# Block 0 of a fused attention and feed-forward kernel: gate rows and second modulation one phase earlier, next block's inputs between VectorE's turns, two more weight residues on GpSimd

## The chip, the cores and the metric

The kernel runs on one core of one Trainium2 chip. Its time is the device time of one execution in microseconds (us); several executions are made, and their median counts. Lower is better.

## What is computed

The input `x` is 2 batches of 4096 tokens with 512 channels. Two sub-layers follow one another, each with a modulated layer norm ahead of it and a gate behind it. Cut to what matters here:

```python
mod = (silu(c) @ wmod).reshape(2, 6, 1, 512)          # c: 2 x 512
sa, ca, ga, sb, cb, gb = (mod[:, q] for q in range(6))
ga, gb = (sign(g) * maximum(abs(g), 0.25) for g in (ga, gb))
h = layernorm(x) * (1 + ca) + sa
lin = lambda mix, W: (h + (prev(h) - h) * mix) @ W.T   # prev: one token back
r, alpha, g = sigmoid(lin(x_r, W_r)), sigmoid(lin(x_a, W_a)), sigmoid(lin(x_g, W_g))
decay, k, v = exp(-softplus(lin(x_w, W_w))), tanh(lin(x_k, W_k)), lin(x_v, W_v)
state[t] = state[t-1] * decay[t] + (alpha * k * v)[t]
mixed = r * state
x = x + ga * ((groupnorm16(mixed) * gn_w + gn_b) * g @ W_out.T + b_out)
h = layernorm(x) * (1 + cb) + sb
x = x + gb * (relu(h @ W1 + b1) @ W2 + b2)
```

## The kernel before, in words

The program has two parts one after the other, `attention` and `feed_forward`. The change touches `attention` alone, and there mostly what happens in its first block. The 8192 tokens are cut into 16 blocks of 512 (`TOK`); block 0 and the last one are written out, the 14 between run in a loop on each engine. Each engine has its own instruction stream and the streams meet at semaphores.

**Products.** Every fp32 product is made of three TensorE products (`split_product`, lines 61 to 63): each operand is split into a rounded part (`hi`, type fp32r) and the residue (`lo`). For a weight `w_hi[m]` is made by ScalarE (`split_hi(m)`, line 94) and the residue `w_lo[m]`, 128 x 2048, by one subtraction (`split_lo(m)`, line 100). Before the change VectorE makes residues 2 and 4, and GpSimd 0, 1, 3, 5 and `NP` (6, the output weight). GpSimd's order in block 0 is `split_lo(3)`, `layer_norm_rstd(1)`, `split_lo(5)`, `split_lo(NP)`.

**Pieces.** There are six projections m = 0 to 5 in the order w, k, a, v, r, g. The input of each is a mix of the block and the block shifted by one token, made in four chunks of 128 channels: piece n = 4m + c. A piece takes four steps: ScalarE scales the shifted rows (`scale_prev`, line 534), VectorE adds the rest (`mix_piece`, line 779), ScalarE rounds it (`hi_piece`, line 542), VectorE takes the residue (`lo_piece`, line 784). `piece(i, n)` on VectorE is `mix_piece(n + 1)` followed by `lo_piece(n)`. The ring of rounded pieces has four places (`HI_RING`), so `hi_piece(n)` waits until TensorE has used piece n - 4; that of the mixed rows has three. TensorE takes a piece with `project(i, m, k)`: 12 matmuls, three for each of four output columns. The outputs go round six PSUM banks, so a column waits until the column six before it has been taken out, by ScalarE (`out_of_psum`, line 572), or for v by VectorE (`use_v`, line 802).

**The block's other work.** VectorE multiplies (`use_a`, `use_v`), scans along the tokens (`scan`), multiplies by r (`use_r`), turns the result in 32 x 32 squares (`turn`, line 829) and takes group means and variances (`group_sum`, `group_center`, `group_variance`). The input of block i + 1 is normalised and turned meanwhile: `turn_rows` on VectorE writes 32 x 32 squares into the tile `turned`, and 16 DMAs on SyncE's queue (`exchange_rows`, line 351) carry them into `xt`. `turn(i, 0)` writes into `turned` too, so it waits until those 16 have landed (`rows_in`), and so does ScalarE's `modulated(i + 1)` (line 601), which makes `hT`, from which the pieces of block i + 1 come.

**What is special in block 0.** Four times 2 x 512 rows of `silu(c) @ wmod` are needed beside the projections. `gate_rows` (line 134, 8 matmuls in the trace at each call) gives ga and, at its second call, gb; its part of wmod lies in the tile `g_sig`. `modulate(1)` (line 107) gives cb and sb; ScalarE copies their rows (`rows_out(1)`, line 582), TensorE turns them into columns (`turn_modulation(1)`, line 116) and VectorE keeps them (`take_modulation(1)`, line 127). `gate_out` (lines 143 to 154) is six VectorE instructions on 2 x 512 rows: a copy from PSUM and five that read the tile `o_stage`; the first raises `gate_step`. Their results are stored to HBM by SyncE. The PSUM rows are shared, so `modulate(1)` waits for the first copy of the first `gate_out` (`gate_step` 1). Before the change the order on TensorE is: w, k, gate rows, a, `modulate(1)`, v, r, `turn_modulation(1)`, second gate rows, g. The second `gate_out` stands on VectorE ahead of piece 20, the first piece of g. On SyncE the store of the second gate stands ahead of `exchange_rows(1)`, and the DMA of wmod's last part ahead of both waits for the first gate rows, which free that tile.

Of the kernel before, what the change touches and what calls it, by code (L numbers as in the profile page):

```python
# [27 lines left out]
KC = D // P  # L28
# [14 lines left out]
NP = len(PROJ)  # L43
# [113 lines left out]
def attention(nc, x, o_out, gate_dram, mixes, w_proj, w_out, b_out, gn, cT_in, wmod, w1_view, silu,  # L157
# [13 lines left out]
    with ExitStack() as ctx:  # L171
# [153 lines left out]
        def _(sp):  # L325
# [43 lines left out]
            load_weight(2)  # L369
            load_weight(3)  # L370
            sp.dma_start(bias[:], b_out.partition_broadcast(batches)).then_inc(bias_in, 16)
# [3 lines left out]
            sp.wait_ge(mod_done, 2)  # L375
            load_wmod("scale", 4)
            load_wmod("shift", 3)
            load_weight(NP)
            sp.wait_ge(gate_rows_done, 1)
            load_wmod("gate", 5)  # L380
            sp.wait_ge(gate_step, GATE_STEPS)
# [28 lines left out]
        def _(pe):  # L410
# [71 lines left out]
            def body(i, before, after):  # L482
                first = not before
                for m in range(2):
                    for k in range(KC):
                        project(i, m, k)
                if first:
                    pe.wait_ge(wmod_in["gate"], 16)
                    pe.wait_ge(h_ready, KC)
                    gate_rows(pe, mod_rows[0], wmod_tile["gate"], silu, gate_rows_done)  # L490
                for k in range(KC):
                    project(i, 2, k)
                if first:
                    pe.wait_ge(gate_step, 1)
                    modulate(1)
                for m in (3, 4):
                    for k in range(KC):
                        project(i, m, k)
                if before:
                    output(i - 1)  # L500
                else:
                    turn_modulation(1)
                    pe.wait_ge(wmod_in["gate"], 32)
                    gate_rows(pe, mod_rows[1], wmod_tile["gate"], silu, gate_rows_done)
                for k in range(KC):
                    project(i, 5, k)
# [18 lines left out]
        def _(act):  # L525
# [105 lines left out]
            def body(i, before, after):  # L631
# [19 lines left out]
                if before:  # L651
                    group_affine(j, 3)
                else:
                    split_hi(4)
                for n in range(12, 15):
                    if after:
                        layer_norm(i + 1, n - 12)
                    pieces(i, n, n + 1)
# [5 lines left out]
                if first:  # L664
                    split_hi(5)
                    rows_out(1)
# [23 lines left out]
                if before:  # L690
                    copy_output(j, 3)
                group_square(i, 0)
                group_square(i, 1)
                if after:
                    hi_piece(i + 1, 1)
                    scale_prev(i + 1, 3)
                    hi_piece(i + 1, 2)
                    scale_prev(i + 1, 4)
                out_of_psum(i, 5, (0, 1))
# [3 lines left out]
                out_of_psum(i, 5, (2, 3))  # L703
                group_square(i, 2)
                if first:
                    split_hi(NP)
                    act.wait_ge(gates_out, 48)
# [28 lines left out]
        def _(dve):  # L736
            def split_lo(m):
                weight_lo(dve, w_hi_set, m, w_raw[:, m], w_hi[:, m], w_lo[:, m], w_ready[m])

# [147 lines left out]
            def body(i, before, after):  # L887
# [21 lines left out]
                if first:  # L909
                    split_lo(2)  # L910
                for c in range(KC):
                    piece(i, 8 + c)
                    if before:
                        turn_back(j, c)
                        if c < KC - 1:
                            group_scale(j, c + 1)
                        else:
                            gate_y(j, 0)
                if first:
                    dve.wait_ge(gate_rows_done, 1)  # L920
                    dve.wait_ge(bias_in, 16)
                    gate_out(dve, gate, gate_raw, bias[:], mod_rows[0], gate_step, 0)
# [6 lines left out]
                if first:  # L929
                    split_lo(4)  # L930
# [11 lines left out]
                if first:  # L942
                    take_modulation(1)
                    dve.wait_ge(gate_rows_done, 2)
                    dve.wait_ge(gates_out, 32)
                    gate_out(dve, gate, gate_raw, bias[:], mod_rows[1], gate_step, GATE_STEPS)
# [8 lines left out]
                for c in range(KC):  # L955
                    if c >= 2:
                        scan(i, c)
                    use_r(i, c)
                    turn(i, c, EXCHANGE * (i + 1) if after else 0)
                    if c > 0:  # L960
                        group_sum(i, c - 1)
# [3 lines left out]
                if after:  # L965
                    mix_piece(i + 1, 0)
                group_center(i, 0)
                group_sum(i, 3)
                if after:
                    piece(i + 1, 0)  # L970
                group_center(i, 1)
                group_variance(i, 0)
                if after:
                    piece(i + 1, 1)
# [48 lines left out]
        def _(pool):  # L1023
# [23 lines left out]
            def body(i, before, after):  # L1047
                if before:
                    for c in range(KC):
                        group_rstd(i - 1, c)  # L1050
                else:
                    split_lo(3)
                if after:
                    layer_norm_rstd(i + 1)
                if not before:
                    split_lo(5)
                    split_lo(NP)
# [481 lines left out]
```

## Time and profile before

| | |
|---|---|
| median of 3 executions | 2748.41 us (2747.69 to 2748.85) |
| the profiled execution, its own time | 2747.4 us |
| span of that execution, first to last instruction | 2745.3 us |
| TensorE busy | 2662.1 us, 97% of the span, 11616 matmuls |
| VectorE busy | 1827.9 us, 67% |
| ScalarE busy | 1115.4 us, 41% |
| GpSimd busy | 721.7 us, 26% |
| granted TensorE clock, mean | 0.984 |

The engines are PE (TensorE), DVE (VectorE), ACT (ScalarE), POOL (GpSimd) and SP (SyncE, whose rows are DMA issues, written SPq). Times of a timeline count from the start of the span. A row of the timeline gives start, duration, engine, line, operation, output and inputs, the number of instructions merged in it and, in brackets, how long the engine stood idle before it and what ended that. Durations overlap: an instruction on PE, DVE or ACT starts before the one ahead of it has written its last element, so a chain is counted from start to start. The granted clock is 1.00 at the upper of its two levels (2.4 GHz) and half of that at the lower (1.2 GHz).

### The profile page before, as it was taken

The numbers are of one execution on the slowest core, as the hardware profiler recorded it, in microseconds if no ns is written. First come the engines' busy times: TensorE is split into PE (matmuls) and PEld (weight loads), VectorE is DVE, ScalarE is ACT, GpSimd is POOL, SyncE is SP. The second block draws the span as 40 slices with busy tenths as digits, with TensorE's granted clock in tenths as the row PEclk, the third lists the DMA queues.
The fourth block names the chain that finished last, engine by engine and source line by source line (L and its number), as shares of the span: only waits on it lengthen the run. The fifth ranks groups of instructions, "written<-read, shape, count | busy, mean of one in ns | idle before, by whom it ended". The sixth has DMA issues, their size and how long they took to land.

```text
span 2745.3 us, 35324 instructions
## 1 busy us (share of the span) xinstructions
PE 2662.1 (97%) x11616; PEld 2180.3 (79%) x11616; DVE 1827.9 (67%) x2976; ACT 1115.4 (41%) x1823; POOL 721.7 (26%) x519
## 2 busy tenths in 40 slices
PE   7799999999999999996799999999999999999998
PEld 4478888888888888885588888888888888888887
DVE  7699999999999999987564544445444554435441
ACT  5377777667767777763221111111111111111111
POOL 2032222222112222222232222222222222222222
PEclk9899999999999999998799999999999999999999
DMA  6111111111111111112402121121202212121110
GB/s 231 31 28 35 46 39 38 46 46 46 46 35 37 34 46 40 36 46 100 165 16 62 49 58 25 51 61 46 61 15 61 61 46 57 19 61 54 53 31 16
DMA packets 308831, 142.38 MB, mean 52 GB/s; under 512 B 256696, under 2 KB 256824, under 8 KB 308288
## 3 DMA queue, kind: packets, MB, share of 16 engines
q1 hardware_dynamic: 308800, 141.98, 19.0%
q8 instruction: 18, 0.29, 0.0%
q14 instruction: 13, 0.11, 0.0%
HBM read 76.92 MB, written 33.57 MB: 40 GB/s over the span
## 4 chain that ended last, share of the span: by engine, by line
PE 51%; DVE 1%; issue 0%
PE f_ps L61 17%; PE f_ps L63 17%; PE f_ps L62 17%; DVE h_lo L1389 0%; DVE xn L1406 0%; DVE x2t L1410 0%; DVE xn L1401 0%; DVE w_hi L1443 0%; DVE h_hi L1387 0%
## 5 line engine op out<-in xcount | busy, mean ns | idle before, releaser
L1459 POOL TENSOR_TENSOR hid_lo<-hid,hid_hi 128x512 fp32r<-128x512 f32 x256 | 381.4, 1490 | 963.3 <-DVE hid_hi L1396 963.3
L61 PE MATMUL ps<-in_hi,w_hi 128*128 128x512 f32 x1536 | 601.2, 391 | 26.8 <-DVE in_lo L784 15.8
L1318 ACT ACTIVATE hid<-f_ps,b 128x512 f32<-128x512 f32 x256 | 176.3, 689 | 1059.2 <-PE f_ps L63 1059.2
L62 PE MATMUL ps<-in_lo,w_hi 128*128 128x512 f32 x1536 | 599.7, 390 | 0.0
L63 PE MATMUL ps<-in_hi,w_lo 128*128 128x512 f32 x1536 | 599.6, 390 | 0.0
L1396 DVE CAST hid_hi<-hid 128x512 fp32r<-128x512 f32 x256 | 109.2, 427 | 711.3 <-PE f_ps L63 613.0
L61 PE MATMUL f_ps<-h_hi,w_hi 128*128 128x512 f32 x1024 | 400.4, 391 | 7.8 <-DVE h_lo L1389 7.8
L62 PE MATMUL f_ps<-h_lo,w_hi 128*128 128x512 f32 x1024 | 399.6, 390 | 0.0
L63 PE MATMUL f_ps<-h_hi,w_lo 128*128 128x512 f32 x1024 | 399.5, 390 | 0.0
L61 PE MATMUL f_ps<-w_hi,hid_hi 128*128 128x512 f32 x1024 | 398.3, 389 | 0.0
L62 PE MATMUL f_ps<-w_lo,hid_hi 128*128 128x512 f32 x1024 | 398.3, 389 | 0.0
L63 PE MATMUL f_ps<-w_hi,hid_lo 128*128 128x512 f32 x1024 | 398.3, 389 | 0.0
L542 ACT ACTIVATE in_hi<-mixed_in 128x512 fp32r<-128x512 f32 x384 | 242.3, 631 | 304.1 <-PE ps L63 274.1
L61 PEld LDWEIGHTS ps<-in_hi,w_hi 128*128 128x128 f32 x1536 | 289.6, 189 | 93.6 <-issue 22.2
L63 PEld LDWEIGHTS ps<-in_hi,w_lo 128*128 128x128 f32 x1536 | 289.7, 189 | 60.3
L62 PEld LDWEIGHTS ps<-in_lo,w_hi 128*128 128x128 f32 x1536 | 289.7, 189 | 59.7
L784 DVE TENSOR_TENSOR in_lo<-mixed_in,in_hi 128x512 fp32r<-128x512 f32 x384 | 273.2, 711 | 70.1 <-ACT in_hi L542 69.4
L779 DVE SCALAR_TENSOR_TENSOR mixed_in<-hT,unmix,mixed_in 128x512 f32<-128x512 f32 x384 | 293.4, 764 | 1.7 <-ACT mixed_in L534 1.6
L534 ACT ACTIVATE mixed_in<-hT,mix 128x512 f32<-128x512 f32 x384 | 273.9, 714 | 6.7 <-DVE in_lo L784 6.7
L1035 POOL TENSOR_TENSOR g_var<-g_sum,share 128x16 f32<-128x16 f32 x64 | 32.1, 501 | 858.2 <-DVE g_sum L850 858.2
L61 PEld LDWEIGHTS f_ps<-h_hi,w_hi 128*128 128x128 f32 x1024 | 192.8, 188 | 49.9 <-POOL w_lo L100 6.2
L63 PEld LDWEIGHTS f_ps<-h_hi,w_lo 128*128 128x128 f32 x1024 | 193.2, 189 | 40.2
(109 smaller groups left out, 3387.3 us busy)
## 6 DMA issues: line engine op xcount, KB each, us to landing
xt<-in_x SPq DMA_DIRECT2D x17, 1024.0 KB, 5.4
o<-o_stage SPq DMA_DIRECT2D x64, 256.0 KB, 2.0
x2t<-in_x SPq DMA_DIRECT2D x16, 1024.0 KB, 5.3
xn<-o SPq DMA_DIRECT2D x16, 1024.0 KB, 6.3
xt<-turned SPq DMA_DIRECT2D x240, 64.0 KB, 2.3
xn<-hT SPq DMA_DIRECT2D x240, 64.0 KB, 2.2
out<-x2t SPq DMA_DIRECT2D x15, 1024.0 KB, 8.1
wmod_y<-in_wmod SPq DMA_DIRECT2D x4, 1024.0 KB, 10.0
```

The source lines that it names most:

```text
L61: pe.matmul(acc, a_hi, b_hi, start=first, stop=False)
L62: pe.matmul(acc, a_hi, b_lo, start=False, stop=False)
L63: return pe.matmul(acc, a_lo, b_hi, start=False, stop=last)
L534: act.activation(mixed_in[:, n % F32_RING], hT[:, c, 0:TOK], ACT.Copy, scale=mix[:, n:n + 1]).then_inc(prev_scaled, 1)
L542: act.activation(in_hi[:, n % HI_RING], mixed_in[:, n % F32_RING], ACT.Copy)\
L779: dve.scalar_tensor_tensor(made, hT[:, c, 1:1 + TOK], unmix[:, n:n + 1], made, ALU.mult, ALU.add).then_inc(mix_ready, 1)
L784: dve.tensor_tensor(in_lo[:, n % HI_RING], mixed_in[:, n % F32_RING], in_hi[:, n % HI_RING].bitcast(F32), ALU.subtract)\
L1035: pool.tensor_tensor(g_var[:, c, :], g_sum[:, c, :], share[:], ALU.mult)\
L1318: act.activation(hid[:, j % 2], up_bank[j % 2], ACT.Relu, bias=b1[:, j:j + 1])\
L1396: dve.tensor_copy(hid_hi[:, j % 2], hid[:, j % 2]).then_inc(hid_hi_set, 1)
L1459: pool.tensor_tensor(hid_lo[:, j % 2], hid[:, j % 2], hid_hi[:, j % 2].bitcast(F32), ALU.subtract).then_inc(hid_lo_set, 1)
```

## The change

- **TensorE, block 0.** The first gate rows come after w and no longer after k, `modulate(1)` after k and no longer after a, `turn_modulation(1)` and the second gate rows after a and no longer after r. All later blocks keep their order, here and on the other engines.
- **VectorE, block 0.** The first `gate_out` stands after piece 8 and no longer after piece 11; `take_modulation(1)` and the second `gate_out` stand after piece 15 and its turn and no longer after piece 19 and `use_v`. `split_lo(2)` and `split_lo(4)` are gone from VectorE. `mix_piece(1, 0)`, `piece(1, 0)` and `piece(1, 1)` stand between the turns of block 0 and no longer behind them.
- **GpSimd, block 0.** `split_lo(2)` and `split_lo(4)` are added: 2, 3, `layer_norm_rstd(1)`, 4, 5, `NP`.
- **ScalarE, block 0.** `rows_out(1)` stands after `split_hi(4)` and no longer after `split_hi(5)`, `split_hi(NP)` right after `split_hi(5)` and no longer at the end. At the end, `hi_piece(1, 1)` and `scale_prev(1, 3)` and the whole of `out_of_psum(0, 5)` stand ahead of the group squares.
- **SyncE.** The two parts of wmod for `modulate(1)` and the bias row go ahead of weight 3 and of the rows of block 1, behind a wait for `modulate(0)`; the output weight goes behind wmod's last part, which waits for the first gate rows.

```diff
@@ -367,17 +367,17 @@
             load_weight(2)
+            sp.wait_ge(mod_done, 2)
+            load_wmod("scale", 4)
+            load_wmod("shift", 3)
+            sp.dma_start(bias[:], b_out.partition_broadcast(batches)).then_inc(bias_in, 16)
             load_weight(3)
-            sp.dma_start(bias[:], b_out.partition_broadcast(batches)).then_inc(bias_in, 16)
             load_x(1)
...
             load_weight(5)
-            sp.wait_ge(mod_done, 2)
-            load_wmod("scale", 4)
-            load_wmod("shift", 3)
-            load_weight(NP)
             sp.wait_ge(gate_rows_done, 1)
             load_wmod("gate", 5)
+            load_weight(NP)
             sp.wait_ge(gate_step, GATE_STEPS)
@@ -481,29 +481,24 @@
                 first = not before
-                for m in range(2):
+                for m in range(NP - 1):
                     for k in range(KC):
                         project(i, m, k)
-                if first:
-                    pe.wait_ge(wmod_in["gate"], 16)
-                    pe.wait_ge(h_ready, KC)
-                    gate_rows(pe, mod_rows[0], wmod_tile["gate"], silu, gate_rows_done)
-                for k in range(KC):
-                    project(i, 2, k)
-                if first:
-                    pe.wait_ge(gate_step, 1)
-                    modulate(1)
-                for m in (3, 4):
-                    for k in range(KC):
-                        project(i, m, k)
+                    if first and m == 0:
+                        pe.wait_ge(wmod_in["gate"], 16)
+                        pe.wait_ge(h_ready, KC)
+                        gate_rows(pe, mod_rows[0], wmod_tile["gate"], silu, gate_rows_done)
+                    elif first and m == 1:
+                        pe.wait_ge(gate_step, 1)
+                        modulate(1)
+                    elif first and m == 2:
+                        turn_modulation(1)
+                        pe.wait_ge(wmod_in["gate"], 32)
+                        gate_rows(pe, mod_rows[1], wmod_tile["gate"], silu, gate_rows_done)
                 if before:
                     output(i - 1)
-                else:
-                    turn_modulation(1)
-                    pe.wait_ge(wmod_in["gate"], 32)
-                    gate_rows(pe, mod_rows[1], wmod_tile["gate"], silu, gate_rows_done)
                 for k in range(KC):
-                    project(i, 5, k)
+                    project(i, NP - 1, k)
@@ -652,6 +647,7 @@
                     split_hi(4)
+                    rows_out(1)
                 for n in range(12, 15):
@@ -663,7 +659,7 @@
                     split_hi(5)
-                    rows_out(1)
+                    split_hi(NP)
                 for n in range(16, 20):
@@ -689,21 +685,27 @@
                     copy_output(j, 3)
+                if first:
+                    hi_piece(i + 1, 1)
+                    scale_prev(i + 1, 3)
+                    out_of_psum(i, 5, range(KC))
                 group_square(i, 0)
...
                 if after:
-                    hi_piece(i + 1, 1)
-                    scale_prev(i + 1, 3)
+                    if not first:
+                        hi_piece(i + 1, 1)
+                        scale_prev(i + 1, 3)
                     hi_piece(i + 1, 2)
                     scale_prev(i + 1, 4)
-                out_of_psum(i, 5, (0, 1))
+                if not first:
+                    out_of_psum(i, 5, (0, 1))
                 if after:
...
                     scale_prev(i + 1, 5)
-                out_of_psum(i, 5, (2, 3))
+                if not first:
+                    out_of_psum(i, 5, (2, 3))
                 group_square(i, 2)
                 if first:
-                    split_hi(NP)
                     act.wait_ge(gates_out, 48)
@@ -734,9 +736,6 @@
         def _(dve):
-            def split_lo(m):
-                weight_lo(dve, w_hi_set, m, w_raw[:, m], w_hi[:, m], w_lo[:, m], w_ready[m])
-
             def take_modulation(phase):
@@ -906,20 +905,18 @@
                     set_current(i + 1)
-                if first:
-                    split_lo(2)
                 for c in range(KC):
                     piece(i, 8 + c)
+                    if first and c == 0:
+                        dve.wait_ge(gate_rows_done, 1)
+                        dve.wait_ge(bias_in, 16)
+                        gate_out(dve, gate, gate_raw, bias[:], mod_rows[0], gate_step, 0)
                     if before:
...
                             gate_y(j, 0)
-                if first:
-                    dve.wait_ge(gate_rows_done, 1)
-                    dve.wait_ge(bias_in, 16)
-                    gate_out(dve, gate, gate_raw, bias[:], mod_rows[0], gate_step, 0)
                 for c in range(KC):
@@ -927,7 +924,10 @@
                 if first:
-                    split_lo(4)
+                    take_modulation(1)
+                    dve.wait_ge(gate_rows_done, 2)
+                    dve.wait_ge(gates_out, 32)
+                    gate_out(dve, gate, gate_raw, bias[:], mod_rows[1], gate_step, GATE_STEPS)
                 for c in range(KC):
@@ -939,11 +939,6 @@
                 use_v(i, 3)
-                if first:
-                    take_modulation(1)
-                    dve.wait_ge(gate_rows_done, 2)
-                    dve.wait_ge(gates_out, 32)
-                    gate_out(dve, gate, gate_raw, bias[:], mod_rows[1], gate_step, GATE_STEPS)
                 piece(i, 20)
@@ -957,20 +952,24 @@
                     turn(i, c, EXCHANGE * (i + 1) if after else 0)
+                    if first and c == 1:
+                        mix_piece(i + 1, 0)
+                    elif first and c > 1:
+                        piece(i + 1, c - 2)
                     if c > 0:
...
                         first_ffn_input(s)
-                if after:
+                if after and not first:
                     mix_piece(i + 1, 0)
...
                 group_sum(i, 3)
-                if after:
+                if after and not first:
                     piece(i + 1, 0)
...
                 group_variance(i, 0)
-                if after:
+                if after and not first:
                     piece(i + 1, 1)
@@ -1049,10 +1048,12 @@
                 else:
+                    split_lo(2)
                     split_lo(3)
...
                 if not before:
+                    split_lo(4)
                     split_lo(5)
```

## Rows read from the trace of the kernel before

**Rows 1.** Busy time in stretches: start:end, length, then busy us (instructions) by engine, clock.

```profile
57.20:97.30 40.10, 40.10 (x162) 28.18 (x161) 28.58 (x36) 21.87 (x33) 5.08 (x1) 1.00 0.09 27
...
97.30:164.00 66.70, 43.84 (x170) 31.49 (x170) 53.36 (x88) 33.44 (x56) 22.39 (x14) 0.87 0.15 32
...
164.00:1240.00 1076.00, 1076.00 (x4748) 891.06 (x4747) 980.95 (x1626) 766.96 (x1316) 256.05 (x196) 1.00 0.17 41
...
105.50:112.70 7.20, 5.50 (x14) 3.95 (x15) 7.13 (x12) 4.61 (x9) 0.00 (x0) 0.57 0.49 77
```

**Rows 2.** Timeline of PE, block 0 and the start of block 1.

```profile
53.69 3.60 PE L134 MATMUL ps<-g_sig,silu 128*2 128x512 f32 x8
...
68.32 7.03 PE L107 MATMUL ps<-wmod_y,silu 128*2 128x512 f32 x16
...
106.89 0.76 PE L61 MATMUL ps<-in_hi,w_hi 128*128 128x512 f32 x1 [5.44 <-issue]
...
107.45 0.63 PE L62 MATMUL ps<-in_lo,w_hi 128*128 128x512 f32 x1
...
107.88 0.63 PE L63 MATMUL ps<-in_hi,w_lo 128*128 128x512 f32 x1
...
132.02 0.79 PE L61 MATMUL ps<-in_hi,w_hi 128*128 128x512 f32 x1 [11.38 <-DVE in_lo L784]
...
146.27 0.49 PE L61 MATMUL ps<-in_hi,w_hi 128*128 128x512 f32 x1 [0.53 <-DVE in_lo L784]
...
163.32 0.50 PE L61 MATMUL ps<-in_hi,w_hi 128*128 128x512 f32 x1 [2.24 <-ACT u L572]
```

**Rows 3.** Timeline of DVE, the same stretch.

```profile
23.44 3.00 DVE L779 SCALAR_TENSOR_TENSOR mixed_in<-hT,unmix,mixed_in 128x512 f32<-128x512 f32 x2 [1.58 <-ACT mixed_in L534]
...
36.74 0.74 DVE L779 SCALAR_TENSOR_TENSOR mixed_in<-hT,unmix,mixed_in 128x512 f32<-128x512 f32 x1
...
45.69 2.28 DVE L100 TENSOR_TENSOR w_lo<-w_raw,w_hi 128x2048 fp32r<-128x2048 f32 x1
...
101.54 0.68 DVE L143 COPY o_stage<-ps 2x512 f32<-2x512 f32 x1 [3.21 <-issue]
...
105.45 0.73 DVE L779 SCALAR_TENSOR_TENSOR mixed_in<-hT,unmix,mixed_in 128x512 f32<-128x512 f32 x1
...
106.11 0.67 DVE L784 TENSOR_TENSOR in_lo<-mixed_in,in_hi 128x512 fp32r<-128x512 f32 x1
...
106.72 1.27 DVE L810 TENSOR_TENSOR_SCAN u<-decay,state,u 128x512 f32<-128x512 f32 x1
...
119.06 0.71 DVE L829 STREAM_TRANSPOSE turned<-u 128x512 f32<-128x512 f32 x1 [5.66 <-DMA xt<-turned]
...
141.45 4.69 DVE L784 TENSOR_TENSOR in_lo<-mixed_in,in_hi 128x512 fp32r<-128x512 f32 x1 [0.97 <-ACT in_hi L542]
...
163.26 0.69 DVE L855 TENSOR_TENSOR turned<-turned,g_rstd 128x512 f32<-128x512 f32 x1 [1.32 <-POOL g_rstd L1041]
```

**Rows 4.** Timeline of POOL, the same stretch.

```profile
20.93 6.63 POOL L100 TENSOR_TENSOR w_lo<-w_raw,w_hi 128x512 fp32r<-128x512 f32 x4 [2.58 <-DVE w_hi L999]
...
47.08 5.36 POOL L100 TENSOR_TENSOR w_lo<-w_raw,w_hi 128x2048 fp32r<-128x2048 f32 x1 [13.34 <-ACT w_hi L94]
...
140.98 4.61 POOL L100 TENSOR_TENSOR w_lo<-w_raw,w_hi 128x2048 fp32r<-128x2048 f32 x1 [63.25 <-ACT w_hi L94]
```

**Rows 5.** Timeline of ACT: the rounding of weights 2 and 5.

```profile
37.49 1.90 ACT L94 ACTIVATE w_hi<-w_raw 128x2048 fp32r<-128x2048 f32 x1
...
70.67 1.91 ACT L94 ACTIVATE w_hi<-w_raw 128x2048 fp32r<-128x2048 f32 x1
```

**Rows 6.** Timeline of SyncE's queue: DMA issues.

```profile
26.19 0.39 SPq L337 DMA_DIRECT2D xt<-in_x  x1
...
105.82 11.49 SPq L351 DMA_DIRECT2D xt<-turned  x16
```

**Rows 7.** Stretch 5 to 25 us: length, clock, DMA share, GB/s.

```profile
5.00:25.00 20.00, 0.86 1.04 382
```

## The prediction, made before the change was built

> **What bounds the kernel now.** I read busy time by stretch first. From 164 us to 1240 us TensorE is busy for all 1076.00 us, 4748 matmuls at 0.227 us each, clock 1.00 [rows 1]. Nothing behind 164 us is edited, so what TensorE gains ahead of that point shifts the rest unchanged. From 57.2 to 97.3 it is full as well; from 97.3 to 164 it is busy 43.84 of 66.70 us [rows 1]. That stretch is where something can be won.
>
> TensorE's timeline, read next, names its waits: 5.44 us before the first matmul of g at 106.89, 11.38 before block 1 at 132.02, 0.53 at 146.27, 2.24 at 163.32 [rows 2], and three short ones. After 5.44 us idle the matmuls come 0.43 us apart (107.45, 107.88) [rows 2] at a clock of 0.57 over the stretch [rows 1], the lower level for most of it: 0.2 us more each.
>
> VectorE's timeline says why. It stands at the second `gate_out` until 101.54 and starts piece 20 only at 105.45; its first `turn` waits 5.66 us, until 119.06, for the exchange; at 141.45 a residue of 0.69 us takes 4.69; at 163.26 it waits 1.32 us for GpSimd [rows 3]. GpSimd's timeline gives the third: `w_lo`, 128 x 2048, from 140.98 for 4.61 us [rows 4]. The blocked instruction ends 0.55 us behind it. So VectorE paces TensorE from 101 to 163 us, and the sum goes along VectorE.
>
> **The change, part by part.**
>
> *TensorE's order.* No matmul is added. Gate rows take 3.5 us, `modulate` 7.0, `turn_modulation` 0.6 [rows 2]; a projection is 48 x 0.227 = 10.9. The first gate rows stood after k at 53.69 [rows 2], so w ends at 42.8. Without a stall the new order is: gate rows to 46.3, k to 57.2, `modulate(1)` to 64.3, a to 75.2, turning and second gate rows to 79.4, v to 90.3, r to 101.2, g to 112.1.
>
> *Residues.* VectorE spent 2.2 us each on two of them (2.28 at 45.69 [rows 3]); GpSimd needs 4.5 for one. GpSimd's was also the one kept waiting: issued at 47.08 it ended at 52.44, 4.47 after VectorE's [rows 3, 4]. So the two lock each other out by whole instructions, and this move costs VectorE 4.1 to 4.6 us wherever it has work, against 2.2. Small pieces alternate: four `w_lo` of 512 took 6.63 us together while VectorE's two took 3.00 [rows 3, 4], so between two residues of GpSimd one VectorE instruction gets through.
>
> What covers the first three locks: weight 2 is rounded at 39.39 [rows 5], so its residue falls at 39.5 to 44 and delays `lo` 5 to 44.6, wanted at 49.0, since gate rows now run ahead of piece 4. ScalarE then waits for `lo` 6 (47.1), empties banks and rounds weight 3 until 50.5: lock to 55.2, `lo` 8 at 55.7, wanted at 64.3. By the same count weight 4 is rounded at 66.5, lock to 71.1, `lo` 12 at 71.7, wanted at 79.4. Nothing on the path. The narrowest place is the hand-over behind `lo` 8: `gate_out`'s first copy, 0.68 us, then ends at 56.3 and `modulate(1)` wants it at 57.2. If that cover of 0.9 us is gone, TensorE waits one for one.
>
> Residues 5 and `NP` are not covered. ScalarE rounds weight 5 after taking out a's banks; before, a ended at 68.3 and the rounding at 72.58 [rows 2, 5], 4.3 later, so now at 79.5 to 79.8. GpSimd has 5 from there to 84.4, one VectorE instruction slips through (0.55), and `NP` goes on to 89.5.
>
> *Second `gate_out`.* Its PSUM rows are ready at 79.4, the very start of that double lock. Six instructions take 3.91 us from 101.54 to 105.45 [rows 3]. No row has one of them against a `w_lo`; between ends: not blocked, it is done at 83.4; blocked, the copy runs at 79.5, the second instruction ends at 85.0 between the residues, the last four (0.6 each, 2.4) behind 89.5, so **91.9**. I take the blocked end: all five read SBUF tiles as the blocked residue at 141.45 does [rows 3]. The Trainium skill, "SBUF — State Buffer", section "Who interferes with whom", says that a VectorE instruction with two SBUF inputs waits out a whole GpSimd instruction that reads SBUF, while one with a single SBUF or PSUM input outside the two-port modes does not; by it the copy passes, its successors don't, and the sum stays as it is. It also speaks against giving VectorE's residues to GpSimd at all.
>
> *Gate store and exchange.* They stand behind `gate_out` on SyncE's queue. From `gate_out`'s end at 105.5 the store and 16 DMAs (issued from 105.82 over 11.49 us) had landed at 119.06 [rows 3, 6], 13.5 later; now 105.4.
>
> *SyncE's loads.* Two MB of wmod pass weight 3 and the rows of block 1; at 382 GB/s [rows 7] they take 5.5 us. The rows, issued at 26.19 [rows 6], would land at 34.4 with that and their own 2.7; VectorE wants them at 36.74 [rows 3], and a further 8 us would only eat cover, since piece 4 is wanted at 46.3. Cost 0. The output weight and wmod's last part are issued at 46.4 and wanted at 79 and 75.8. Cost 0.
>
> *Behind 91.9, along VectorE.* (a) Before, at 105.45 the pieces 16 to 19 (0.66 + 0.61 each [rows 3]) and eight products (0.61 each) were already done; now these 9.9 us follow, so VectorE reaches piece 20 at 101.8 against 105.45: **3.6 earlier**. (b) From piece 20 to the first turn it took 8.0 us (105.45 to 119.06 less the wait of 5.66 [rows 3]); with the waits of (c) it comes there at 111, when the exchange has landed: **5.7 saved**; what is late next is piece 23. (c) TensorE waits at 90.3 for `lo` 16 until 93.9 (a product, a mix and a residue behind 91.9), then its third and fourth columns wait for v's first two products, 98.2 and 99.4 (three products, three pieces and one product behind 91.9, then two more); so r's first piece ends at 100.7 instead of 93.0 and r at 108.9. `hi` 22 and 23 wait until pieces 18 and 19 are used, 106.2 and 108.9, and VectorE for them: **1.4 lost**. (d) Residue `NP` and its rounding leave block 1: 4.0 of lock, 0.97 for ScalarE at 141.45, 1.32 for GpSimd at 163.26 [rows 3]: **6.3 saved**.
>
> *Pieces of block 1 between the turns, g's banks emptied early.* The same instructions in another order. From the first turn to piece 0's residue VectorE now has eleven instructions, 7.6 us: 118.7, and g ends at 108.9 + 10.9 = 119.8: the 11.38 us are gone. Pieces 1 and 2 come late, by some 1.0 and 2.7 us, as scan and means stand between; the wait now at 163.32 stays as some 1 us. These waits are VectorE's pace, counted above. ScalarE's new order holds g's banks until piece 0's residue is there; wanted 1.4 us into block 1, so no cost, and one for one if that residue comes late.
>
> Sum: 3.6 + 5.7 - 1.4 + 6.3 = 14.2 earlier at the point that is now 163.32. The start after the 3.6 us gap may be at the lower clock: between 0 and the nine or so slow matmuls that a 5.44 us gap brought, 1.8; I take 0.2, since r's first piece waits in either case, so **14.0**. The profiled execution took 2747.4 us, 1.0 below the median of 2748.41; 2747.4 - 14.0 = 2733.4, 2734.4 from the median; between them **2734**.
>
> **The rivals.**
>
> 1. *Forecast*: `gate_out` is caught by the double lock. 10 to 18 us, 2730 to 2738. Chance 0.60.
> 2. *It is not caught*, because two partitions wait less or the residues run earlier. Then VectorE is stopped only at `use_a` and restarts at 89.5, 3.1 us earlier: 17 to 18 us; with no lock at all TensorE itself paces, 22. 2725 to 2730. For: no row shows it blocked. Against: the row at 141.45. Chance 0.14.
> 3. *Block 1 gives nothing*: saving (d) turns into waits for ScalarE, whose order is new, or for TensorE. 14.0 - 6.3 = 7.7: 2740. For: ScalarE has been the late one at 163.32 [rows 2]. Against: it loses a rounding of 1.8 us there. Chance 0.11.
> 4. *The clock stays low, slower than before.* The gaps at 90.3, 95, 98 and 123 to 129 keep TensorE at 1.2 GHz from 90.3 on, 0.2 us per matmul, and VectorE follows through the ring of four. Over 42 such matmuls, 8.5 us, bring it to within 5.5 us of before (2742); 70 of them use the gain up, which is the point from which it decides, and 98 make it slower by 5.5. All of r, g and the first pieces of block 1, 130 or so, would be 12 us slower, 2760. For: the cold stretch at 106.89. Against: its low clock ended within 7.2 us [rows 1], and behind the gap of 2.24 us the first matmul lasted 0.50 us against 0.76 at 106.89 [rows 2]. Chance slower 0.07, same 0.08.
>
> Could the change not do what it says? Handing VectorE's residues on to free VectorE does so in name only, as priced above; the rest of it is what the sum counts.
>
> **How the numbers follow.** Cases 1 to 3 hold 0.85 and span 2725 to 2741; with up to 1.8 us for the start of (c) the range is 2725 to 2742. A measurement here can tell about 0.2%, 5.5 us, from no change. Faster by more than that: cases 1, 2 and 3, 0.85; same 0.08; slower 0.07.
>
> **What would show it.** In the changed profile: second `gate_out` copy near 79.5 and its end near 92; two `w_lo` back to back from 79.8 to 89.5; r's first matmul near 94 behind 3 to 4 us of idling; the exchange's first issue near 92; first matmul of block 1 near 120 with no wait above 1 us; no `w_lo` behind 90 and the third column of block 1's piece 8 near 149. It is wrong if `gate_out` ends before 86, if `modulate(1)` starts after 58, if a `lo` ahead of piece 16 stops TensorE, or if the clock between 94 and 130 stays below 0.7.

## The result, and the profile after

The changed kernel takes **2734.15 us** (median of 5 executions, 2733.37 to 2736.22) against 2748.41 us before: ratio 0.9951, 95% interval 0.9936 to 0.9965, that is 14.3 us or 0.5% less. The profiled execution's span is 2732.4 us, 12.9 less than before. The forecast was 2734, the range 2725 to 2742.

Busy time by stretch, columns as in [rows 1]:

```profile
90.00:150.40 60.40, 49.38 (x200) 39.00 (x199) 57.11 (x97) 36.93 (x62) 17.93 (x14) 0.94 0.16 35
...
97.70:101.50 3.80, 3.56 (x9) 2.60 (x10) 3.80 (x7) 0.96 (x3) 0.00 (x0) 0.63 0.62 96
...
151.00:1227.00 1076.00, 1076.00 (x4749) 890.91 (x4748) 980.38 (x1625) 767.15 (x1316) 255.50 (x194) 1.00 0.17 41
```

From 151 us on TensorE is full again, 1076.00 of 1076.00 us, as it was from 164 on. All of the gain lies ahead of that: the point that stood at 163.32 [rows 2] comes at 150.37. TensorE's timeline of the changed kernel:

```profile
75.30 3.60 PE L134 MATMUL ps<-g_sig,silu 128*2 128x512 f32 x8
...
93.42 0.47 PE L61 MATMUL ps<-in_hi,w_hi 128*128 128x512 f32 x1 [3.40 <-issue]
...
97.70 0.50 PE L61 MATMUL ps<-in_hi,w_hi 128*128 128x512 f32 x1 [2.65 <-DVE u L801]
...
98.90 0.79 PE L61 MATMUL ps<-in_hi,w_hi 128*128 128x512 f32 x1 [0.24 <-DVE u L801]
...
102.06 0.41 PE L62 MATMUL ps<-in_lo,w_hi 128*128 128x512 f32 x1
...
124.06 0.50 PE L61 MATMUL ps<-in_hi,w_hi 128*128 128x512 f32 x1 [0.93 <-DVE in_lo L783]
...
129.51 0.80 PE L61 MATMUL ps<-in_hi,w_hi 128*128 128x512 f32 x1 [2.43 <-DVE in_lo L783]
...
150.37 0.50 PE L61 MATMUL ps<-in_hi,w_hi 128*128 128x512 f32 x1 [1.37 <-ACT u L567]
```

The waits of 5.44 us ahead of g and 11.38 us ahead of block 1 are gone; block 1's first matmul has no wait at all. New are 3.40 us ahead of r, 2.65 inside its first piece and 2.43 ahead of block 1's third piece. VectorE, GpSimd and SyncE at those times:

```profile
78.99 0.68 DVE L143 COPY o_stage<-ps 2x512 f32<-2x512 f32 x1 [1.44 <-issue]
...
79.70 4.86 DVE L145 SCALAR_TENSOR_TENSOR o_stage<-o_stage 2x512 f32<-2x512 f32 x1
...
84.60 4.71 DVE L147 TENSOR_SCALAR o_stage<-o_stage 2x512 f32<-2x512 f32 x1
...
89.34 0.68 DVE L150 SCALAR_TENSOR_TENSOR o_stage<-o_stage 2x512 f32<-2x512 f32 x1
...
101.24 0.73 DVE L778 SCALAR_TENSOR_TENSOR mixed_in<-hT,unmix,mixed_in 128x512 f32<-128x512 f32 x1
...
107.57 0.69 DVE L783 TENSOR_TENSOR in_lo<-mixed_in,in_hi 128x512 fp32r<-128x512 f32 x1 [1.36 <-ACT in_hi L537]
...
111.62 0.71 DVE L828 STREAM_TRANSPOSE turned<-u 128x512 f32<-128x512 f32 x1
...
132.49 0.69 DVE L783 TENSOR_TENSOR in_lo<-mixed_in,in_hi 128x512 fp32r<-128x512 f32 x1
...
148.28 0.70 DVE L859 STREAM_TRANSPOSE square_normed<-turned 128x512 f32<-128x512 f32 x1
```

```profile
65.94 4.62 POOL L100 TENSOR_TENSOR w_lo<-w_raw,w_hi 128x2048 fp32r<-128x2048 f32 x1 [9.51 <-ACT w_hi L94]
...
79.38 9.65 POOL L100 TENSOR_TENSOR w_lo<-w_raw,w_hi 128x2048 fp32r<-128x2048 f32 x2 [8.82 <-ACT w_hi L94]
```

```profile
91.75 10.81 SPq L351 DMA_DIRECT2D xt<-turned  x16
```

The second `gate_out` is cut in three: its copy runs freely, its second instruction takes 4.86 us until the first residue is done, its third 4.71 until the second is done (9.65 us of `w_lo`, from 79.38), and only then do the rest follow. The exchange is issued from 91.75 and VectorE's first turn, at 111.62, waits for nothing. The residue at 132.49 takes 0.69 us where it took 4.69 [rows 3].

### The profile page after: what moved, and what is told of

It is laid out like the page before. It is cut to its first block, busy times and chain, and to the rows that moved or that the text cites. A ratio compares the mean times of both kernels' runs of the same rounds, so it can differ in the third digit from the quotient of the medians.

```text
span 2732.4 us, 35324 instructions
## 1 busy us (share of the span) xinstructions
PE 2659.0 (97%) x11616; PEld 2179.0 (80%) x11616; DVE 1830.3 (67%) x2974; ACT 1116.7 (41%) x1823; POOL 730.2 (27%) x521
## 4 chain that ended last, share of the span: by engine, by line
PE 51%; DVE 1%; issue 0%
PE f_ps L61 17%; PE f_ps L62 17%; PE f_ps L63 17%; DVE h_lo L1390 0%; DVE xn L1407 0%; DVE x2t L1411 0%; DVE xn L1402 0%; DVE w_hi L1444 0%; DVE h_hi L1388 0%
## 5 line engine op out<-in xcount | busy, mean ns | idle before, releaser
L783 DVE TENSOR_TENSOR in_lo<-mixed_in,in_hi 128x512 fp32r<-128x512 f32 x384 | 279.8, 729 | 73.8 <-ACT in_hi L537 73.1
L778 DVE SCALAR_TENSOR_TENSOR mixed_in<-hT,unmix,mixed_in 128x512 f32<-128x512 f32 x384 | 285.0, 742 | 1.5 <-ACT mixed_in L529 1.5
L529 ACT ACTIVATE mixed_in<-hT,mix 128x512 f32<-128x512 f32 x384 | 274.2, 714 | 11.4 <-DVE in_lo L783 11.3
```

What stands on the lines that cost most here:

```text
L529: act.activation(mixed_in[:, n % F32_RING], hT[:, c, 0:TOK], ACT.Copy, scale=mix[:, n:n + 1]).then_inc(prev_scaled, 1)
L778: dve.scalar_tensor_tensor(made, hT[:, c, 1:1 + TOK], unmix[:, n:n + 1], made, ALU.mult, ALU.add).then_inc(mix_ready, 1)
L783: dve.tensor_tensor(in_lo[:, n % HI_RING], mixed_in[:, n % F32_RING], in_hi[:, n % HI_RING].bitcast(F32), ALU.subtract)\
```

## The experiments

Executions of one kernel differ by 1 to 5 us, the kernel before, run again beside each group of experiments, had medians from 2747.91 to 2748.53, and the first matmul of w comes anywhere from 27.0 to 28.3 us. So beside each median stands a count from one profile that leaves that start out: from the first matmul of w to VectorE's third `turn_back` in block 1 (148.28 in the changed kernel), behind which the last wait of TensorE ends.

| kernel | median us (lowest to highest) | ratio to before (95%) | count us |
|---|---|---|---|
| before | 2748.41 (2747.54 to 2748.85) | | 132.98 |
| changed | 2734.15 (2733.37 to 2736.22) | 0.9951 (0.9936 to 0.9965) | 120.69 |
| 1: residues 2, 4 on VectorE | 2734.21 (2732.38 to 2735.88) | 0.9949 (0.9936 to 0.9963) | 121.34 |
| 2: output weight late again | 2734.68 (2734.04 to 2734.89) | 0.9952 (0.9938 to 0.9966) | 120.97 |
| 3: residues 4, 5, 6 on VectorE | 2730.60 (2728.96 to 2732.56) | 0.9935 (0.9921 to 0.9948) | 116.33 |
| 4: next inputs behind the turns | 2735.77 (2734.86 to 2739.00) | 0.9958 (0.9945 to 0.9972) | 120.57 |
| 5: before, exchange first | 2742.52 (2741.01 to 2744.16) | 0.9981 (0.9972 to 0.9990) | 127.35 |
| 6: before, SyncE's order alone | 2747.96 (2745.17 to 2749.53) | 1.0000 (0.9991 to 1.0009) | 132.62 |
| 7: gap before r filled | 2733.00 (2731.53 to 2736.63) | 0.9951 (0.9938 to 0.9965) | 118.79 |
| 8: as 3, residue 6 later | 2728.76 (2727.62 to 2729.63) | 0.9929 (0.9915 to 0.9943) | 113.79 |
| 9: as 5, output weight early | 2738.61 (2738.38 to 2740.04) | 0.9966 (0.9954 to 0.9979) | 123.35 |

The theory: VectorE paces from the second `gate_out` to the third `turn_back`, so what shortens its chain counts one for one, and what only reorders it does not. The main rival: TensorE's own waits are what counts.

**1. Residues 2 and 4 back on VectorE**, ahead of piece 8 and of `take_modulation(1)`, and off GpSimd.

```diff
+                if first:
+                    split_lo(2)
...
+                    split_lo(4)
                     take_modulation(1)
...
-                    split_lo(2)
                     split_lo(3)
...
-                    split_lo(4)
                     split_lo(5)
```

> The changed kernel with residues 2 and 4 back on VectorE at their old places (ahead of piece 8; ahead of the second modulation's columns). Theory: the locks of residues 2 and 4 were covered by the gate rows and modulate(1), so giving them back changes nothing on the path: within 1.5 us of the changed kernel (2732.7 to 2735.7), second gate_out still between 79 and 92.5. Rival: GpSimd's longer lock (4.6 against 2.2 us) is paid twice on the path, so this kernel is 4 to 5 us faster than the changed one (2729 to 2730). Second rival: VectorE is relieved by the move, so this one is 2 to 4 us slower (2736 to 2738).

2734.21 against 2734.15, count 0.65 us longer: giving those two residues to GpSimd brought nothing and cost nothing that the times could show. Their locks, and VectorE's own 2.2 us, fall where the gate rows and `modulate(1)` cover them. The 0.65 us lies behind them: counted from w, piece 20 starts at 73.41 us against 73.65, and only the stretch from there to the first turn is longer, 11.28 against 10.38, in an execution whose clock was low for longer:

```profile
98.00:102.00 4.00, 4.00 (x10) 3.02 (x10) 4.00 (x8) 1.24 (x2) 0.00 (x0) 0.50 0.63 97
```

**2. The output weight's rounding at the end of block 0 again.**

```diff
                     split_hi(5)
-                    split_hi(NP)
...
                 if first:
+                    split_hi(NP)
                     act.wait_ge(gates_out, 48)
```

> The changed kernel with the output weight's rounding back at the end of ScalarE's block 0, so that its residue is locked out in block 1 and not behind the second gate_out. Theory: the residue's lock costs VectorE some 4.5 us wherever VectorE is the pace: gate_out ends near 87 and not 91.4, r starts without the 3.4 us gap, but the lock and ScalarE's rounding come back in block 1 (5 us); the two cancel, 2732.5 to 2736. Rival: the delay of gate_out is not on the path (TensorE paces there), so only the loss in block 1 is seen: 2738 to 2740. Second rival: only block 0 counts: 2729 to 2730.

2734.68, count 0.28 longer: the two cancel. In its profile the second `gate_out`'s last instruction starts at 86.31 and not 90.77, and the lock is back in block 1, as these VectorE rows show, the last of them with the wait for GpSimd:

```profile
86.31 0.68 DVE L154 TENSOR_TENSOR o_stage<-bias,o_stage 2x512 f32<-2x512 f32 x1
...
128.74 4.68 DVE L783 TENSOR_TENSOR in_lo<-mixed_in,in_hi 128x512 fp32r<-128x512 f32 x1 [0.51 <-ACT in_hi L537]
...
150.53 0.69 DVE L854 TENSOR_TENSOR turned<-turned,g_rstd 128x512 f32<-128x512 f32 x1 [1.32 <-POOL g_rstd L1040]
```

So a residue on GpSimd costs VectorE some 4.5 us in either place.

**3. Residues 4, 5 and 6 on VectorE**, one ahead of piece 12 and two behind the second `gate_out`, and off GpSimd.

```diff
+                if first:
+                    split_lo(4)
                 for c in range(KC):
                     piece(i, 12 + c)
...
+                    split_lo(5)
+                    split_lo(NP)
...
-                if not before:
-                    split_lo(4)
-                    split_lo(5)
-                    split_lo(NP)
```

> The changed kernel with residues 4, 5 and 6 on VectorE: 4 in its wait ahead of piece 12, 5 and 6 behind the second gate_out (2.2 us each); GpSimd keeps 0 to 3. Theory: the double lock (9.6 us of GpSimd across gate_out) is the largest remaining cost; gate_out ends near 83, the two residues near 87.5, piece 20 starts 4 us earlier, and the cold start in r shrinks: 3.5 to 6 us faster than the changed kernel, 2728 to 2731. Rival: TensorE and the ring set the pace of that stretch, so nothing or up to 1.5 us is gained: 2732.7 to 2734.2.

2730.60, count 4.4 shorter, and the runs don't overlap with those of the changed kernel. VectorE's rows: `gate_out` starts at the same point and is done in 3.9 us; the two residues take 4.48 together where GpSimd's took 9.65.

```profile
79.42 0.68 DVE L143 COPY o_stage<-ps 2x512 f32<-2x512 f32 x1 [1.79 <-issue]
...
82.73 0.68 DVE L154 TENSOR_TENSOR o_stage<-bias,o_stage 2x512 f32<-2x512 f32 x1
...
83.34 4.48 DVE L100 TENSOR_TENSOR w_lo<-w_raw,w_hi 128x2048 fp32r<-128x2048 f32 x2
```

On TensorE the gap ahead of r is gone, and one wait is left inside r's first piece, with matmuls 0.43 us apart behind it:

```profile
94.06 0.80 PE L61 MATMUL ps<-in_hi,w_hi 128*128 128x512 f32 x1 [2.26 <-DVE u L804]
94.66 0.63 PE L62 MATMUL ps<-in_lo,w_hi 128*128 128x512 f32 x1
```

**4. Block 1's inputs behind the turns again**, on VectorE and ScalarE.

```diff
-                    if first and c == 1:
-                        mix_piece(i + 1, 0)
-                    elif first and c > 1:
-                        piece(i + 1, c - 2)
...
-                if after and not first:
+                if after:
                     mix_piece(i + 1, 0)
```

> The changed kernel with the next block's pieces behind the turns of block 0 again, and ScalarE's end of block 0 in its old order. Theory: VectorE paces from 91 to 150 us and does the same instructions in either order, so block 1's first matmul comes 4 to 5 us later (near 124) but the later waits shrink by as much: at most 1.5 us slower, 2733 to 2736. Rival: TensorE's wait ahead of block 1 is what counts, so its 4 to 5 us are lost: 2738 to 2740.

2735.77; the runs overlap with the changed kernel's, so 1.6 us is not told from no change, while the rival's 4 to 5 us is not seen. TensorE's rows show the wait ahead of block 1 back, and VectorE's row that it reaches the third `turn_back` all the same (count 120.57 against 120.69):

```profile
123.22 0.49 PE L61 MATMUL ps<-in_hi,w_hi 128*128 128x512 f32 x1 [4.17 <-DVE in_lo L776]
...
127.15 0.79 PE L61 MATMUL ps<-in_hi,w_hi 128*128 128x512 f32 x1 [1.77 <-ACT g_sig L567]
```

```profile
101.37 0.73 DVE L771 SCALAR_TENSOR_TENSOR mixed_in<-hT,unmix,mixed_in 128x512 f32<-128x512 f32 x1
...
110.27 0.71 DVE L821 STREAM_TRANSPOSE turned<-u 128x512 f32<-128x512 f32 x1
...
148.23 0.70 DVE L852 STREAM_TRANSPOSE square_normed<-turned 128x512 f32<-128x512 f32 x1
```

But the equal counts hide two differences of opposite sign. From piece 20 (the first of these rows) to the first turn VectorE took 8.90 us here and 10.38 in the changed kernel, whose slow matmuls from 98.90 on fall into that stretch. From the first turn to the third `turn_back` it took 37.96 us here and 36.66 in the changed kernel. The other profiles without a residue in block 1 agree: 36.6 to 36.7 us with the new order (experiments 1, 3, 7 and 8), 37.9 with the old one (experiment 9). So the new order does shorten VectorE's chain, by 1.3 us, which the medians alone can't tell.

**5. The kernel before with the exchange first.**

```diff
+            exchange_rows(1)
             sp.wait_ge(gate_step, 2 * GATE_STEPS)
             sp.dma_start(gate_views[2], gate).then_inc(gates_out, 16)
-            exchange_rows(1)
```

> The kernel before with one edit: on SyncE the 16 exchange DMAs stand ahead of the wait for the second gate_out and its store. Theory: the exchange lands near 84 and VectorE's wait of 5.66 us ahead of its first turn is gone, one for one since VectorE paces: 5 to 6.5 us faster than the kernel before, 2742 to 2743.5. Rival: the wait is hidden and turns up in front of TensorE's results or ScalarE: within 1.5 us of before (2747 to 2749). Second rival: the 11.38 us gap of TensorE goes with it: 2736 to 2738.

2742.52, 5.4 to 5.9 us faster than before (the runs of before beside it have the median 2747.91), count 5.6 shorter, for VectorE's wait of 5.66 us [rows 3]. TensorE's wait ahead of block 1 shrinks from 11.38 to 5.93 us, by nearly the same amount.

```profile
126.17 0.79 PE L61 MATMUL ps<-in_hi,w_hi 128*128 128x512 f32 x1 [5.93 <-DVE in_lo L784]
...
157.48 0.50 PE L61 MATMUL ps<-in_hi,w_hi 128*128 128x512 f32 x1 [2.26 <-ACT u L572]
```

**6. SyncE's load order alone, on the kernel before.** The edit is the first hunk of the change's diff.

> The kernel before with SyncE's part of the change alone (wait for modulate(0), wmod's parts and bias ahead of weight 3; output weight behind wmod's last part). Theory: the changed kernel's block 0 starts 0.67 us earlier because weight 3's transfer is held back and the first loads land sooner: first w_lo near 20.3 and not 20.9, and 0.3 to 1.0 us faster than before. Rival: that head start is chance between executions: first w_lo near 20.9, no difference. Second rival: the longer queue ahead of block 1's rows delays them: 1 to 3 us slower.

2747.96 against 2747.91 beside it: no difference in time. In its profile the first `w_lo` starts at 20.24, as the theory had it, and w at 27.57; but in experiment 9, without that order, they start at 20.32 and 27.64. Over all profiles w starts at 27.02 to 27.91 with the order (eight) and at 27.64 to 28.26 without it (three): a head start of a few tenths is neither shown nor ruled out. The runs show no cost of the longer queue either.

**7. TensorE's gap before r filled** with gate-row matmuls whose result is not used.

```diff
+                    elif first and m == 3:
+                        pe.wait_ge(mod_set, 2)
+                        for k in range(KC):
+                            pe.matmul(mod_rows[0], silu[:, k, :], wmod_tile["gate"][:, k, :],
+                                      start=k == 0, stop=k == KC - 1)
```

> The changed kernel with one more set of gate-row matmuls (3.5 us, its result is not used) on TensorE between v and r, where it idles from 90.0 to 93.4. Theory: the low clock from 98.9 to 102 (some 1.6 us) follows from the idling ahead of it, so with the gap filled it goes or shrinks and r ends 1 to 1.5 us earlier: 0.5 to 1.5 us faster than the changed kernel. Rival: the later gap of 2.65 us alone brings the low clock: no difference, or up to 0.5 us slower.

Its busy time in the same two stretches as above shows the clock at 1.00 in both, where the changed kernel had 0.63 in the second:

```profile
93.40:97.70 4.30, 1.78 (x8) 0.98 (x6) 4.30 (x8) 2.65 (x4) 0.00 (x0) 1.00 0.63 97
...
97.70:101.50 3.80, 3.56 (x16) 2.79 (x16) 3.80 (x7) 1.25 (x2) 0.00 (x0) 1.00 0.64 99
```

The count is 1.9 us shorter, 1.5 of it between piece 20 and the first turn, which lie 8.89 us apart:

```profile
100.48 0.73 DVE L783 SCALAR_TENSOR_TENSOR mixed_in<-hT,unmix,mixed_in 128x512 f32<-128x512 f32 x1
...
109.37 0.71 DVE L833 STREAM_TRANSPOSE turned<-u 128x512 f32<-128x512 f32 x1
```

The median, 2733.00, is 1.15 lower, but the runs overlap. What the slow matmuls cost in that stretch, some 1.5 us, is shown twice, as experiment 4 took 8.90 us there. That filling the gap is what kept the clock up is not shown: this is one execution, the fastest of five, and in experiment 3 a single wait of 2.26 us, with no gap ahead of r, had slow matmuls behind it.

**8. As 3, with residue 6 ahead of piece 22.**

```diff
                 if before:
                     y_lo_chunk(j, 3)
+                else:
+                    split_lo(NP)
                 piece(i, 22)
```

> The changed kernel with residues 4, 5 and 6 on VectorE, as in the run with three residues moved, but residue 6 ahead of piece 22, where VectorE waits 1.2 and 0.6 us for ScalarE, and not behind the second gate_out. Theory: use_v comes 2.2 us earlier, so the 2.26 us wait inside r's first piece and its cold matmuls go, and residue 6 costs about 1 us in its new place: 1 to 2.5 us faster than that run, 2728 to 2729.6. Rival: VectorE's total is what counts, so the place makes no difference: 2730 to 2731.

2728.76, 1.8 us below experiment 3 and 5.4 below the changed kernel: the lowest median of all. The runs overlap with those of experiment 3 (2728.96 to 2732.56), so the 1.8 us rests on the profile, whose count is 2.5 shorter. With residue 6 in it, VectorE's stretch from piece 20 to the first turn takes 10.19 us against 9.97 without it. TensorE has no wait ahead of r and 0.23 us inside its first piece:

```profile
91.70 0.50 PE L61 MATMUL ps<-in_hi,w_hi 128*128 128x512 f32 x1 [0.23 <-DVE u L804]
...
142.90 0.50 PE L61 MATMUL ps<-in_hi,w_hi 128*128 128x512 f32 x1 [1.30 <-ACT u L567]
```

**9. As 5, with the output weight's rounding behind that of weight 5.**

```diff
                     split_hi(5)
+                    split_hi(NP)
                     rows_out(1)
```

> The kernel before with two edits: the exchange ahead of the second gate's store, and the output weight's rounding right behind that of weight 5 on ScalarE, so that its residue falls at 77 to 82 us, where VectorE has waits and then idles from 89 to 98. Theory: the lock and ScalarE's rounding leave block 1 (4.0 + 1.0 us) and cost nothing earlier: 5 us faster than with the exchange alone, 2737 to 2738.5; what is left to the changed kernel, 3 to 4 us, is the gate's earlier place on VectorE. Rival: the residue's lock delays pieces 16 to 18 and with them r on TensorE, so 2 us or less are left: 2740.5 to 2742.5.

2738.61, 3.9 us below experiment 5, a little over the range given; count 4.0 shorter. GpSimd's two residues stand where VectorE loses one more wait, 4.25 us, ahead of an idle time:

```profile
71.59 10.11 POOL L100 TENSOR_TENSOR w_lo<-w_raw,w_hi 128x2048 fp32r<-128x2048 f32 x2 [18.34 <-ACT w_hi L94]
```

```profile
78.00 4.25 DVE L784 TENSOR_TENSOR in_lo<-mixed_in,in_hi 128x512 fp32r<-128x512 f32 x1 [0.77 <-ACT in_hi L542]
...
97.60 0.37 DVE L127 TENSOR_SCALAR modulation<-ps 128x4 f32<-128x4 f32 x4 [7.36 <-PE ps L116]
...
113.08 0.71 DVE L829 STREAM_TRANSPOSE turned<-u 128x512 f32<-128x512 f32 x1
...
150.99 0.71 DVE L860 STREAM_TRANSPOSE square_normed<-turned 128x512 f32<-128x512 f32 x1
```

The early lock costs little: counted from w, piece 20 starts 0.3 us later than in experiment 5. It is the saving that is below the 5.0 us expected: from the first turn to the third `turn_back` VectorE takes 37.91 us against 42.18, 4.3 less.

## Why the prediction was right, and where its steps were off

- *Order of TensorE, and the first three locks*: borne out. The second gate rows start at 75.30 and end at 78.9 (79.4 forecast), residue 4 runs at 65.94 (66.5), and no wait of TensorE lies between 34 and 93 us. All of it is 0.5 to 0.7 us early, since w started 0.67 us earlier than in the profile of before, which the sum did not hold; experiment 6 does not show that the load order is why.
- *Second `gate_out`*: borne out. Two residues from 79.38 (79.5 to 79.8), one instruction through between them, the end at 91.4 (91.9). The Trainium skill, "SBUF — State Buffer", section "Who interferes with whom", says that a `tensor_scalar` can enter a two-port mode and can then contend with GpSimd. The trace agrees: the third instruction, a `tensor_scalar` with a single SBUF input, was held for 4.71 us, where it takes 0.41 in the `gate_out` of before. Experiment 3 shows the price of the two residues by taking them away.
- *Gate store and exchange (b)*: the wait is gone, and experiment 5 shows it worth 5.4 to 5.9 us by itself (5.7).
- *Order of VectorE (a)*: piece 20 starts 4.2 us earlier (3.6), the head start of 0.67 included.
- *(c) was too small*: 1.4 us lost were forecast, and 0.2 more for the clock; 2.4 were lost (first turn 7.4 us earlier, against 4.2 + 5.66). The failed step is the 0.2, taken because r's first piece waits in either case. The clock stayed up through most of that piece and fell in its last column, behind the waits: from 98.90 seven matmuls take 3.2 us up to the next, where 1.6 would do. In experiments 4 and 7, with no slow matmuls behind those waits, the stretch from piece 20 to the first turn takes 8.9 us and not 10.4, against 8.0 before without the exchange's wait. So the clock's part was about 1.5 us and the ring's waits 0.9. In experiment 4 the slow matmuls did lie where the prediction had put them, and cost next to nothing.
- *(d) was too large*: 6.3 forecast, 5.05 found (from 139.74 to 161.24 before, 131.83 to 148.28 now), and not all of that is the residue's. The failed step is the wait of 1.32 us at 163.26: it stands on VectorE behind the third `turn_back` at 161.24, which releases TensorE by way of ScalarE, so it was never on that chain. In experiment 2 it comes back with the lock. From the first turn to the third `turn_back` VectorE takes 42.18 us before, 37.91 in experiment 9 and 37.96 in experiment 4, both without the residue and in the old order: its leaving is worth 4.2 to 4.3 us, about its lock of 4.0, and the rest comes from the new order.
- *Inputs between the turns*: priced at nothing, as the same instructions in another order, but worth 1.3 us on VectorE's chain by experiment 4. *Residues 2 and 4*: priced at nothing, and nothing is what experiment 1 could find.
- *The sum* along VectorE is 4.2 + 5.66 - 2.4 + 4.2 for the residue + 1.3 for the order, 12.95 us as measured, at the point where 14.2 less 0.2 was forecast; errors of both signs partly cancel. Without the head start it is 12.3, by the counts. The medians differ by 14.3, the profiled spans by 12.9; that difference is within what executions of one kernel differ by, so it is partly luck that the median came out at the 2734 forecast.

The third `turn_back` of the kernel before:

```profile
161.24 0.70 DVE L860 STREAM_TRANSPOSE square_normed<-turned 128x512 f32<-128x512 f32 x1
```

In medians, counted from 2747.91, the exchange ahead of the gate gives 5.4 us (experiment 5), the residue out of block 1 gives 3.9 (experiment 9), and the remaining 4.5 go with the gate's earlier place on VectorE and the rest of the change. Of the rivals, the uncaught `gate_out` and the lasting low clock are ruled out by the rows at 79.70 and by a clock of 1.00 from 109 to 120 us and 0.93 or more up to 151. That block 1 gives nothing is ruled out by experiment 9.

## What to carry to other kernels

Count an edit along the engine that paces, from the point where it is late to the point where it releases the bound engine, and leave out waits behind that point. Price a new order of the same instructions too: here it took 1.3 us off the chain (experiment 4). Handing work from a busy engine to an idle one is a loss where the two exclude each other by whole instructions, the second is slower, and nothing covers the lock (experiment 3; covered, it cost nothing in experiment 1); such work can go into the busy engine's own waits (experiment 8). A transfer that others wait for should not stand on a queue behind a store that nobody waits for (experiment 5).

## What was not expected of the hardware

In the changed kernel's profile the 3.40 us of idling ahead of r left the granted clock at its upper level for the six matmuls behind it; it fell behind a second wait of 2.65 us. With the first gap filled, a wait of 2.52 us did not bring it down (experiment 7), but in experiment 3 one of 2.26 us did, with TensorE busy ahead of it. In experiments 4 and 1, with waits much like those of the changed kernel, the matmuls were slow from 93.55 and 93.70 on, and fast again from 97.84 and from 103.8. So where the clock falls, and for how long, changes from execution to execution, and with it the stretch from piece 20 to the first turn: 8.9 us in experiment 4, 10.4 in the changed kernel, 11.3 in experiment 1.
